# Moments of expert attention computed on ScalarE, and the first FFN weights loaded during routing

### What does this kernel compute?

```python
    x = x + _L0_xattn_ref(_layernorm(x, axis=-1), ...)
    x = x + _L0_ffn_ref(_layernorm(x, axis=-1), ...)     # expert attention: 8 heads, 8 experts for v and for o
    x = x + _L1_xattn_ref(ctx_1024, ctx_1024, _layernorm(x, axis=-1), ...)
    x = x + _L1_ffn_ref(_layernorm(x, axis=-1), ...)     # 8 experts, top 2, capacity 1280

    # expert attention
    xv = jnp.einsum('bsd,hedp->bshep', x, v_w.reshape(H, E, D, P))
    v = jnp.einsum('bshep,bshe->bhsp', xv, gate_v)
    att = jax.nn.softmax(jnp.einsum('bhqp,bhkp->bhqk', q, k) * SCALE, axis=-1)
    ctx = jnp.einsum('bhqk,bhkp->bqhp', att, v)
    weighted = ctx[:, :, :, None, :] * gate_o[..., None]
    out = jnp.einsum('bshep,hepd->bsd', weighted, o_w.reshape(H, E, P, D))

    # FFN of experts
    h = _gelu(jnp.einsum('ecd,edf->ecf', xg, w1) + b1[:, None, :])
    y = jnp.einsum('ecf,efd->ecd', h, w2) + b2[:, None, :]
```

### What does the change do?

In expert attention ScalarE computes the moments, by a plain sum and then a sum of squares about the mean, at two places of a group: the sums after its split of the weights, the squares between the scalings of the first and the second pair of blocks. VectorE's bn_stats and the merge of its halves go; two small operations write mean and variance at the end. In routing the whole weights of expert 0 (2 MB) are loaded on ScalarE's queue behind the stores of X and split by ScalarE and GpSimd in the last four rounds; the FFN's own load and split of expert 0 go.

```diff
@@ expert_attention, ScalarE
+            def measure_mean(n, g):
+
+                rows = bass.ds(g * GB, GB)
+                act.wait_ge(x_added, (n + NG) * GB)
+                act.wait_ge(measured, n + 1)
+                for b in range(GB):
+                    nc.scalar.activation(spare[b][:], row(X, g * GB + b), ACT.Copy,
+                                         accum_out=sums[:, bass.ds(g * GB + b, 1)]).then_inc(summed, 1)
+                act.wait_ge(summed, n * GB + GB)
+                nc.scalar.activation(nmean[:, rows], sums[:, rows], ACT.Copy, scale=-1.0 / D).then_inc(nmean_done, 1)
+
+            def measure_squares(n, g):
+                act.wait_ge(nmean_done, n + 1)
+                for b in range(GB):
+                    ins = nc.scalar.activation(spare[b][:], row(X, g * GB + b), ACT.Square, bias=nmean[:, bass.ds(g * GB + b, 1)],
+                                               accum_out=squares[:, bass.ds(g * GB + b, 1)])
+                ins.then_inc(measured, 1)
...
                 split_high(n + NG, u)
+                measured_group = act.snap((g + NG - 1) % NG)
+                measure_mean(n, measured_group)
                 act.wait_ge(gn_done, n + 1)
                 for b in range(GB):
+                    if b == GB // 2:
+                        measure_squares(n, measured_group)
                     act.wait_ge(e_done, n * NU + out_unit[b, LAST] + 1)
@@ expert_attention, VectorE
-            def measure(n, g):
-
-                dve.wait_ge(x_added, (n + NG) * GB)
-                for b in range(g * GB, (g + 1) * GB):
-                    nc.vector.bn_stats(row(moments.rearrange("p b h k -> p b (h k)"), b), row(X, b)).then_inc(measured, 1)
...
-                measure(n, (g - 1) % NG)
                 dve.wait_ge(m_free, n * NM + at["S3"] + 3)
                 nc.vector.reciprocal(rr[:], rs[:]).then_inc(rr_done, 1)
...
-                dve.wait_ge(measured, (n + 1) * GB)
+                dve.wait_ge(measured, n + 1)
...
-            measure(SH * NG, NG - 1)
-            dve.wait_ge(measured, (SH * NG + 1) * GB)
-            merge_moments(nc, dve, moments, gap, mv, merged)
+            dve.wait_ge(measured, SH * NG + 2)
+            nc.vector.tensor_scalar(mv[:, :, 0], nmean[:], -1.0, None, ALU.mult).then_inc(merged, 1)
+            nc.vector.tensor_scalar(mv[:, :, 1], squares[:], 1.0 / D, None, ALU.mult).then_inc(merged, 1)
@@ route
+            for q in range(NP):
+                pool.wait_ge(wh_done, q + 1)
+                cols = slice(q * PW, (q + 1) * PW)
+                nc.gpsimd.tensor_tensor(W0[1][:, cols], raw[:, cols], W0[0][:, cols].bitcast(F32), ALU.subtract)
...
+            act.dma_start(raw[:], fw_dram[0]).then_inc(raw_in, 16)
...
+            copies(0, NB // U - 4)
+            act.wait_ge(raw_in, 16)
+            for k in range(NP):
+                split_high(k)
+                copies(NB // U - 4 + k, NB // U - 3 + k)
@@ expert_ffn
-            load_piece(0, 0)
-            load_piece(0, 1)
-            for q in range(2, NP):
-                sp.wait_ge(wl_done, q - 1)
-                load_piece(0, q)
-            for q in range(2):
-                sp.wait_ge(wl_done, NP + q - 1)
-                load_piece(1, q)
+            load_piece(1, 0)
+            load_piece(1, 1)
...
-            for q in range(NP):
-                split_high(q, q, 0)
+            act.sem_inc(wh_done, NP)
...
-            for q in range(NP):
-                split_low(q, q, 0)
+            dve.sem_inc(wl_done, NP)
```

More of the change, by code:

```diff
@@ L734, in link, with expert_attention @@
         ins.then_inc(self.chained, 1)
-def expert_attention(nc, X, mv, moments, gap, gate, const, rsc, xs, raw, W0, hw_dram, xs_dram, keep):
+def expert_attention(nc, X, mv, gate, const, rsc, xs, raw, W0, hw_dram, xs_dram, keep):
     n = "ea_"
@@ L802, in expert_attention @@
         v_done, cc_done, cl_done = sem("v_done"), sem("cc_done"), sem("cl_done")
-        measured, merged = sem("measured"), sem("merged")
+        sums, squares, nmean = sb("sums", [P, NB]), sb("squares", [P, NB]), sb("nmean", [P, NB])
+        spare = [sb(f"spare{b}", [P, D]) for b in range(GB)]
+        summed, nmean_done, measured, merged = sem("summed"), sem("nmean_done"), sem("measured"), sem("merged")
         block = ctx.enter_context(nc.Block())
@@ L854, in _ @@
             act.sem_inc(scaled, 2 * GB)
+            act.sem_inc(measured, 1)
             def split_high(k, u):
@@ L891, in _ @@
             groups(act, body)
+            measure_mean(SH * NG, NG - 1)
+            measure_squares(SH * NG, NG - 1)
         @block.gpsimd
@@ L1006, in _ @@
                         body(h * NG + g, h, after, g, s)
-            measure(SH * NG, NG - 1)
-            dve.wait_ge(measured, (SH * NG + 1) * GB)
-            merge_moments(nc, dve, moments, gap, mv, merged)
+            dve.wait_ge(measured, SH * NG + 2)
+            nc.vector.tensor_scalar(mv[:, :, 0], nmean[:], -1.0, None, ALU.mult).then_inc(merged, 1)
+            nc.vector.tensor_scalar(mv[:, :, 1], squares[:], 1.0 / D, None, ALU.mult).then_inc(merged, 1)
+            dve.wait_ge(merged, 2)
         @block.tensor
@@ L1159, in top_two, with route @@
     return count
-def route(nc, X, mv, rstd, const, wr, wr_in, logit, xn_dram, sum_dram, x_out, keep):
+NP = 4
+FC = FF // P
+FW = KC * FF + FC * D
+PW = FW // NP
+def route(nc, X, mv, rstd, const, wr, wr_in, logit, xn_dram, sum_dram, x_out, W0, fw_dram, keep):
     n = "ro_"
@@ L1178, in route @@
         zero, zero_set, zero_out = sb("zero", [1, D]), sem("zero_set"), sem("zero_out")
+        raw, raw_in, wh_done = sb("raw", [P, FW]), sem("raw_in"), sem("wh_done")
         xn_out = [sem(f"xn_out{u}") for u in range(U)]
@@ L1225, in _, with copies, split_high @@
                               X[:, 8 * k:8 * k + 8, :]).then_inc(x_out, 16)
[L1226 to L1229, removed]
+            act.dma_start(raw[:], fw_dram[0]).then_inc(raw_in, 16)
+            def copies(begin, end):
+                with act.Fori(begin, end) as k:
+                    for u in range(U):
+                        act.wait_ge(x_turned, k * U + u + 1)
+                        nc.scalar.activation(xT[u][:], psX[u][:, 0:KC * T].rearrange("p (c t) -> p c t", c=KC), ACT.Copy).then_inc(xT_ready, 1)
+            def split_high(q):
+                nc.scalar.activation(W0[0][:, q * PW:(q + 1) * PW], raw[:, q * PW:(q + 1) * PW], ACT.Copy).then_inc(wh_done, 1)
+            copies(0, NB // U - 4)
[3 more added lines that the diff above has]
+                copies(NB // U - 4 + k, NB // U - 3 + k)
         @block.tensor
@@ L1408, in _, with expert_ffn @@
                 add(NB - U + u, u)
-def expert_ffn(nc, const, fw_dram, b1, b2, b_in, table, xn_dram, sum_dram, x_out, keep):
+def expert_ffn(nc, const, W, fw_dram, b1, b2, b_in, table, xn_dram, sum_dram, x_out, keep):
     n = "ff_"
     NBLK = FE * EB
-    NP = 4
-    FW = KC * FF + FC * D
-    PW = FW // NP
     HP = 2
@@ L1433, in sem @@
             return keep.enter_context(nc.semaphore(n + name))
-        W = [[sb(f"W{s}{l}", [P, FW], F32R) for l in range(2)] for s in range(2)]
         stage = [sb(f"stage{u}", [P, PW]) for u in range(2)]
@@ L1583, in split_high @@
             def split_high(k, q, s):
-                act.wait_ge(stage_in[q % 2], (k - q) * 8 + 16 * (q // 2) + 16)
+                act.wait_ge(stage_in[q % 2], (k - q) * 8 - 16 * (NP // 2) + 16 * (q // 2) + 16)
                 nc.scalar.activation(W[s][0][:, q * PW:(q + 1) * PW], stage[q % 2][:], ACT.Copy).then_inc(wh_done, 1)
@@ L1901, in build @@
                 expert_inputs(nc, X, mv, rstd, const, selw, gate, xs_dram, xs, raw, W0, io["hw"], signals)
-                expert_attention(nc, X, mv, moments, gap, gate, const, rsc, xs, raw, W0, io["hw"], xs_dram, signals)
+                expert_attention(nc, X, mv, gate, const, rsc, xs, raw, W0, io["hw"], xs_dram, signals)
         with ExitStack() as ctx:
@@ L1914, in build @@
             x_out = sem("x_out")
-            route(nc, X, mv, rstd, const, wr, wr_in, logit, xn_dram, sum_dram, x_out, keep)
+            W = [[ctx.enter_context(nc.sbuf_tensor(f"fw{s}{l}", [P, FW], F32R)) for l in range(2)] for s in range(2)]
+            route(nc, X, mv, rstd, const, wr, wr_in, logit, xn_dram, sum_dram, x_out, W[0], io["fw"], keep)
             dispatch(nc, logit, const, weight, take, slot, keep)
             slot_tokens(nc, slot, weight, const, table, keep)
-            expert_ffn(nc, const, io["fw"], b1, b2, b_in, table, xn_dram, sum_dram, x_out, keep)
+            expert_ffn(nc, const, W, io["fw"], b1, b2, b_in, table, xn_dram, sum_dram, x_out, keep)
             store_sums(nc, sum_dram, out, keep)
```

### Where does the old version spend its time?

The page is one execution under the profiler, slowest core; times in us unless marked ns, Lnnn a source line. Parts: engine busy times, 40 slices in busy tenths (PEclk is TensorE's granted clock), DMA queues, the critical chain, the costliest instruction groups (busy, mean ns, idle before and its releaser), DMA issues. The chain is left out here.

```text
span 3190.7 us, 68587 instructions
## 1 busy us (share of the span) xinstructions
PE 2962.4 (93%) x18532; PEld 2461.2 (77%) x18532; DVE 2333.1 (73%) x6535; ACT 1474.0 (46%) x5220; POOL 1459.6 (46%) x1832
## 2 busy tenths in 40 slices
PE   5999799999999999999999999997999967999995
PEld 4777777777777777777777777776777755999995
DVE  5888487787777787777787777786899946555562
ACT  4888423333333333333333333332788812666663
POOL 3666534443344433344433343434455502666774
PEclk9999599999999999999999999998999958999998
DMA  2000412211222211211211122222000032333333
GB/s 88 15 15 12 162 53 73 73 66 57 73 73 73 73 69 53 73 73 73 73 72 53 69 73 73 73 73 79 14 13 13 10 106 62 84 79 80 85 66 79
DMA packets 111658, 205.59 MB, mean 64 GB/s; under 512 B 10369, under 2 KB 41346, under 8 KB 110850
## 3 DMA queue, kind: packets, MB, share of 16 engines
q1 hardware_dynamic: 91266, 175.97, 15.7%
q0 software_dynamic: 15360, 20.98, 4.0%
q10 hardware_dynamic: 4864, 6.82, 0.7%
HBM read 138.72 MB, written 31.46 MB: 53 GB/s over the span
## 5 line engine op out<-in xcount | busy, mean ns | idle before, releaser
L995 DVE SCALAR_TENSOR_TENSOR X<-ea_psE,ea_gn,X 128x256 f32<-128x256 f32 x1536 | 613.9, 476 | 40.8 <-PE ea_psE L1074 40.8
L974 DVE SCALAR_TENSOR_TENSOR raw<-ea_psE,ea_G,raw 128x128 f32<-128x128 f32 x1536 | 440.3, 342 | 27.0 <-PE ea_psE L1046 23.5
L902 POOL TENSOR_TENSOR raw<-raw 128x128 f32<-128x128 f32 x256 | 145.8, 570 | 672.3 <-DVE raw L974 672.3
L1046 PE MATMUL ea_psE<-W,xs 128*128 128x512 f32 x1536 | 409.0, 406 | 0.0
L1074 PE MATMUL ea_psE<-ea_W,ea_cs 128*128 128x512 f32 x1536 | 399.0, 406 | 9.5 <-DVE X L995 9.4
L1074 PE MATMUL ea_psE<-W,ea_cs 128*128 128x512 f32 x1536 | 399.0, 407 | 9.5 <-DVE X L995 8.9
L1046 PE MATMUL ea_psE<-ea_W,xs 128*128 128x512 f32 x1536 | 407.7, 405 | 0.0
L266 ACT ACTIVATE x_pr<-x_psS,x_nm 128x128 f32<-128x128 f32 x1024 | 367.5, 411 | 59.7 <-DVE x_nm L389 59.6
L313 POOL TENSOR_TENSOR x_pr<-x_pr,x_rr 128x512 f32<-128x512 f32 x256 | 270.3, 1066 | 251.2 <-DVE x_rr L393 251.0
L888 ACT ACTIVATE raw<-ea_psE,ea_gn 128x256 f32<-128x256 f32 x512 | 200.6, 475 | 389.8 <-PE ea_psE L1074 389.8
L1074 PEld LDWEIGHTS ea_psE<-W,ea_cs 128*128 128x128 f32 x1536 | 273.6, 188 | 100.3 <-DVE X L995 45.3
(11 more groups left out here) (189 smaller groups left out, 5646.5 us busy)
## 6 DMA issues: line engine op xcount, KB each, us to landing
xs<-xs_dram SPq DMA_DIRECT2D x66, 1024.0 KB, 5.8
ea_stage<-in_hw SPq DMA_DIRECT2D x64, 288.0 KB, 5.7
ea_W<-ea_split SPq DMA_DIRECT2D x64, 288.0 KB, 2.6
W<-ea_split SPq DMA_DIRECT2D x64, 288.0 KB, 2.6
ff_stage<-in_fw SPq DMA_DIRECT2D x32, 512.0 KB, 4.2
x_cT<-in_ctxT SPq DMA_DIRECT2D x64, 128.0 KB, 2.0
xs_dram<-ei_xs SPq DMA_DIRECT2D x32, 256.0 KB, 2.0
X<-in_x SPq DMA_DIRECT2D x4, 1024.0 KB, 11.6
```

The costliest lines, as they stand in the source:

```text
L902: nc.gpsimd.tensor_tensor(vv[b], va[b][0], va[b][1], ALU.add).then_inc(v_done, 1)
L974: ins = nc.vector.scalar_tensor_tensor(out=acc, in0=src, scalar=w, in1=acc, op0=ALU.mult, op1=ALU.add)
L995: nc.vector.scalar_tensor_tensor(out=xb, in0=src, scalar=gn[:, b, 2 * j + e:2 * j + e + 1], in1=xb, op0=ALU.mult, op1=ALU.add).then_inc(ad ...
L1046: ins = nc.tensor.matmul(out, xs[u][:, b, px, c, :], W[s][pw][:, col:col + 512], start=(k == 0), stop=(k == len(PARTS) * KC - 1))
```

### How long did it take before?

| what | value |
|---|---|
| median of 3 executions | 3192.42 us |
| the profiled execution's own time | 3192.55 us |
| its span | 3190.7 us |
| TensorE busy (matmul) | 2962.4 us, 93% |
| VectorE busy | 2333.1 us, 73% |
| ScalarE busy | 1474.0 us, 46% |
| GpSimd busy | 1459.6 us, 46% |
| bn_stats of expert attention (L949), 400 to 2150 us | 248 of 410 ns |
| read of ScalarE's accumulator (L266's) | mean 252 ns |
| first weight piece split in the FFN, at | 2672.55 us |
| first transposes of tokens in the FFN, at | 2674.59 us |
| one group of expert attention (q projection at 1000.41 and at 1028.53) | 28.1 us |

### What was expected?

TensorE was taken as the limiter in expert attention, about 28.1 us a group. Savings of 80 us less 4, then minus 7, plus 3 and plus 1, gave minus 79 from 3192.4: 3113 us, range 3096 to 3142 us.

### Did it help?

Run time went down by 1.7%.

| | kernel before | whole change |
|---|---|---|
| median | 3192.43 us (3187.24 to 3195.83, 4 executions) | 3136.15 us (3135.81 to 3138.69, 4 executions) |
| ratio to before | | 0.9827 (0.981 to 0.9844) |
| span of the profiled execution | 3190.7 us | 3134.3 us |
| VectorE busy | 2333.1 us | 2249.0 us |
| ScalarE busy | 1474.0 us | 1717.4 us |

What follows compares the result with a forecast made beforehand.

Steps and rivals of the forecast that it cites:

- main term: Expert attention: moving the moments to ScalarE closes TensorE's three weight-load waits in each group, 80 us in all.
- tight places: Expert attention: 4 us taken off the 80 us saving, leaving 76 us.
- 64 groups x 1.25 = 80 us: Expert attention: weight-load waits of 1.44 us a group, about 1.25 us above ordinary spacing, should close in 64 groups.
- The way to the other side: Expert attention: ScalarE's sums and squares make scalings late, TensorE waits 1.6 us a group, ending at 3212 us; slower 0.03.
- Minus 7 us: FFN's start: with weights present the first hidden matmuls start near 2677 instead of 2684.40, saving 7 us.
- plus 3 us: Routing: the 2 MB load shares DMA engines with the stores of X and may hold the rounds, costing 3 us.
- the 4 us that I had booked for this part of the change: Routing and FFN: a gain of 4 us predicted from loading weights in routing, minus 7 us and plus 3 us.
- The last moments: The last moments, now a chain on ScalarE, were to add 1 us.

### Why was the prediction right in direction and 23 us too large?

**What was forecast, and what came.** I forecast 3113 us (3096 to 3142), 79 us below 3192.4; it is 3136.15 us, 56 below. The time lies in the range and the mechanism was the right one: the moments, computed on VectorE ahead of its additions to X, held TensorE up, and without them there the stall is gone. But the size of the main term was wrong by 23 us, and the terms for tight places and for routing were off too, by 4 and 5 us.

**The main cause.** TensorE stalled in each of the 64 groups of expert attention because VectorE took the moments (four bn_stats, 1.3 us) just ahead of its additions to X, while TensorE's ring of six PSUM buffers stood full. That is shown, not only argued: with the moments still on VectorE, but placed after the additions, and nothing given to ScalarE, the kernel took 3135.3 us, as fast as the change, with VectorE's work in a group unchanged (22.2 against 22.0 us). With the moments taken twice at the old place it took 3337.4 us. With the attention part of the change alone, and routing and FFN as before, it took 3134.2 us. ScalarE's part in the gain is only that it takes the work away from the wrong place.

**The step that failed: "64 groups x 1.25 = 80 us".** The stall was sized from the idle times of the weight loads, 0.76 + 0.34 + 0.34 us less the ordinary spacing. The trace of the kernel before shows why that is too much. The first two weight loads after a stop follow each other by 0.11 us instead of 0.23, so each stop costs the matmuls some 0.12 us less than the gap between the loads shows. The idle time of the matmuls themselves, whose ends are modelled, would have said too little: 18.3 us in the stage past its first group. What counts is the distance between the starts of matmuls: the last 36 output matmuls and the way to the next group took 9.40 us before and 8.48 us after, 0.92 us a group. The group fell from 28.12 to 27.21 us and the stage from 1806.6 to 1750.0 us, 56.7 us. 0.33 us x 64 = 21 us of the term weren't there; the other 2 us are the first group, which got no shorter, and seven groups that took only 27.95 us before. What I should have asked is how long the group can be at least. In the trace the start of one 128x512 matmul follows that of the last by about 0.23 us, from which the 36 give 8.4 us, and the kernel after takes 8.48. Past the first group no matmul of the stage waits for another engine there, and every group takes 27.20 to 27.23 us, so at this spacing of matmuls no move of other engines had more to win in this stage.

The Trainium skill gives, on "TensorE: Matmul & The Clock Gate", section "Wait — 56ns, not 53.3ns?", 215.7 ns from start to start for back-to-back matmuls of 512 columns at the full clock. These output matmuls, fp32r and each with a weight load of its own, show about 0.233 us at a granted clock of 1.00, 8% more, and the measurement decides.

**"I take off 4 us for tight places."** There were none to take off. ScalarE's sums take 0.40 us apiece and the squares 0.49, the first scalings begin 3.2 us behind the first of the 36 matmuls where they began 3.1 us behind it, and past the first group no wait of TensorE on ScalarE or VectorE is left. The way to the other side that I named, scalings that come late and cost 1.6 us a group, didn't happen at all.

**"Minus 7 us" at the FFN's start, "plus 3 us" in routing.** The first, for hidden matmuls that no longer wait for weights, was good: from dispatch to the first hidden matmuls it takes 6.4 us less. The second, for the 2 MB load beside the stores of X, was mis-sized: routing takes 7.8 us more. I had seen that the 2 MB load shares the DMA engines with stores (4.0 us more waiting for a stored block), and missed that its issue alone holds ScalarE for 3.2 us at the head of the stage, where the copies wait behind it, and that VectorE's normalisation slows beside GpSimd's split (0.7 us). With the routing part alone the kernel took 3192.5 us, a ratio of 0.9998 (0.9988 to 1.0007): no gain. With the load issued one round later the first logits came 3.3 us sooner, and 1.5 us of that went to a longer wait for the stores. So the 4 us that I had booked for this part of the change aren't there.

The Trainium skill says on "DMA: Bandwidth & Descriptors", section "Issuing engines are not separate DMA queues", that DMAs started by different engines run on the same 16 DMA engines and interleave. The trace agrees: VectorE waited 7.35 us for a 128 KB store on SyncE's queue while ScalarE's queue moved the stores of X and the load. That store landed 11.1 us after its issue, the same block's in the kernel before after 6.3 us.

**The last moments**, forecast at plus 1 us, cost 1.6 us: ScalarE's chain with VectorE's two small operations takes from 2155.78 to 2160.1, 4.3 us, for what took VectorE 2.7 us (2212.86 to 2215.5).

**The sum again, with what was measured:** -56.7 in expert attention, +1.6 for the last moments, +7.8 and -6.4 around the FFN's start, -2.8 in stretches that the change doesn't touch and that vary from run to run by more than that: -56.5 us, against -56.3 between the medians. The main term was 23 us too large, and routing, the FFN's start and the last moments add 6 us to that miss. The 4 us taken off for nothing and the 2.8 us that the change didn't make bring it back to 23 us, which is luck.

### What carries over to other kernels?

Before work is moved to another engine, look whether it only stands in the wrong place of its own: here one call moved down by twenty lines brought the kernel from 3193.2 to 3135.3 us, and the whole attention part of the change to 3134.2 us. A stall of TensorE is sized by the distance between the starts of matmuls and a floor for the stage. The idle time of weight loads says too much (1.25 us a group against 0.92), that of the matmuls too little (0.3 us). A load that is moved forward into another stage brings its issue time, its bytes and its split there; count what that stage waits for before booking the saving.

### What did the runs show of the hardware?

- With the moments taken twice, one wait of TensorE of 1.8 to 2.1 us in each group of 30 us was enough for the granted clock to fall to half for a moment in 40 of 63 groups; each such group took 1.2 us more. In the other 23 waits of 1.6 to 2.1 us left it at 1.00, so the length of the wait alone doesn't decide. Waits of about 0.3 us in the kernel before left it at 1.00 in every group past the first. So doubling a cost of 1.3 us that was on the path cost 144 us and not 84.
- A normalisation on VectorE (tensor_scalar, 128x256, fp32, from SBUF to SBUF) took 1.92 us instead of 0.41 while GpSimd ran a 128x1024 subtraction of 2.42 us, once in each of four rounds. In all four it began 0.65 us after the subtraction and ended about 0.15 us after its end.
- The issue of one 2 MB load held ScalarE's queue for 3.22 us; the load landed 17.1 us after its issue, behind the 4 MB of stores on the same queue. The issue time doesn't go by size: the four stores of 1 MB just ahead of it on that queue, all alike, took 0.41, 0.60, 1.49 and 3.71 us to issue. What makes the later ones longer, no run here shows.
